# The mean of ctx summed on ScalarE, one-hot columns built ahead of the minimum, and x2 transposed into three PSUM banks

**Profile.** The page is one execution under the profiler, slowest core; times in us unless marked ns, Lnnn a source line. Parts: engine busy times, 40 slices in busy tenths (PEclk is TensorE's granted clock), DMA queues, the critical chain, the costliest instruction groups (busy, mean ns, idle before and its releaser), DMA issues.

```text
span 52.9 us, 991 instructions; the slowest of 8 cores (52.4 to 52.9 us)
## 1 busy us (share of the span) xinstructions
PE 47.6 (90%) x242; PEld 28.9 (55%) x242; DVE 33.9 (64%) x75; ACT 21.8 (41%) x43; POOL 20.8 (39%) x51
## 2 busy tenths in 40 slices
PE   1999889889999999799999999999999999999700
PEld 1767768573565755143352455263368788888400
DVE  0006777799657999779799999998395770010420
ACT  0901956550643698364392537199310004002000
POOL 3797189920469906857001962008062000000000
PEclk9999999999999999999999999999999999999999
DMA  0293899899930000000000000000000000000041
GB/s 0 65 333 101 170 298 241 223 310 285 291 142 0 19 0 0 0 0 6 0 0 0 0 0 0 0 0 0 12 0 0 0 0 0 0 0 0 0 145 53
DMA packets 1589, 3.57 MB, mean 67 GB/s; under 512 B 176, under 2 KB 816, under 8 KB 1456
## 3 DMA queue, kind: packets, MB, share of 16 engines
q1 hardware_dynamic: 1440, 3.44, 23.3%
q10 hardware_dynamic: 144, 0.07, 0.4%
HBM read 3.25 MB, written 0.26 MB: 66 GB/s over the span
## 4 chain that ended last, share of the span: by engine, by line
PE 76%; DMA 6%; DVE 5%; issue 4%; POOL 1%; ACT 1%; DVEq 1%; ACTq 0%; POOLq 0%
PE psum L703 38%; PE psum L724 18%; DMA ctx<-ctx_in 6%; PE psum L676 4%; PE psum L665 3%; DVE stats L355 3%; PE psum L718 2%; PE psum L757 2%; PE psum L672 2%; PE psum L785 2%; PE psum L711 1%; PE psum L769 1%; PE psum L837 1%; ACT x2T L581 1%; PE psum L803 1%
## 5 line engine op out<-in xcount | busy, mean ns | idle before, releaser
L703 PE MATMUL psum<-w,x2T 128*128 128x512 f32 (+2 forms) x48 | 21.6, 567 | 0.2 <-ACT x2T L581 0.2
L703 PEld LDWEIGHTS psum<-w,x2T 128*128 128x128 f32 x48 | 8.1, 189 | 7.2 <-issue 6.6
L409 DVE SCALAR_TENSOR_TENSOR w<-words,psum 128x512 f32<-128x512 uint8 (+1 forms) x19 | 10.9, 622 | 1.2 <-PE psum L676 0.7
L724 PE MATMUL psum<-w_down,hiddenT 128*128 128x266 f32 (+1 forms) x40 | 9.5, 386 | 0.0
L724 PEld LDWEIGHTS psum<-w_down,hiddenT 128*128 128x128 f32 x40 | 7.3, 190 | 1.8 <-issue 0.7
L417 DVE SCALAR_TENSOR_TENSOR w_down<-down_words,psum 128x512 f32<-128x512 uint8 (+1 forms) x9 | 5.6, 684 | 2.1 <-PE psum L672 2.0
L565 ACT ACTIVATE pool_scales<-psum 128x512 f32<-128x512 f32 (+1 forms) x7 | 4.0, 578 | 5.8 <-PE psum L676 4.8
L271 POOL TENSOR_TENSOR w<-pool_words,pool_scales 128x512 f32<-128x512 bf16 (+1 forms) x5 | 5.5, 1103 | 2.2 <-ACT pool_scales L565 1.7
L274 POOL TENSOR_TENSOR w_down<-pool_words,pool_scales 128x512 f32<-128x512 bf16 x2 | 2.3, 1162 | 5.5 <-ACT pool_scales L565 5.5
L657 PE MATMUL psum<-const-bfloat16-1.0 128*128 128x256 bf16 x14 | 3.1, 418 | 1.1 <-PEq L101 1.1
L593 ACT ACTIVATE hiddenT<-psum 128x512 f32<-128x512 f32 (+1 forms) x3 | 1.7, 562 | 5.2 <-PE psum L718 5.2
(11 more groups left out here) (117 smaller groups left out, 66.3 us busy)
## 6 DMA issues: line engine op xcount, KB each, us to landing
words<-words_in SPq DMA_DIRECT2D x2, 512.0 KB, 6.7
down_words<-down_in SPq DMA_DIRECT2D x1, 1024.0 KB, 10.1
words<-words_in SPq DMA_DIRECT2D x1, 352.0 KB, 4.1
ctx<-ctx_in SPq DMA_DIRECT2D x1, 256.0 KB, 3.1
x<-x_in SPq DMA_DIRECT2D x1, 256.0 KB, 3.0
table_words<-tables_in SPq DMA_DIRECT2D x1, 130.5 KB, 3.1
zq<-zeros_in SPq DMA_DIRECT2D x1, 128.0 KB, 4.5
out<-y SPq DMA_DIRECT2D x1, 128.0 KB, 1.9
```

What stands on the lines that cost most here:

```text
L409: dve.scalar_tensor_tensor(out=w_gu[c][gu][:, t, 0:WIDTH[c]], in0=byte(words[c][:, gu, :], t), scalar=-CENTRE, in1=gather_bank(n)[:, 0:WID ...
L703: mm = pe.matmul(psum[:, acc_bank[c][gu], 0:width], x2T[:, t, :], w_gu[c][gu][:, t, 0:width], start=(t == 0), stop=(t == KT - 1), skip_gro ...
L724: return pe.matmul(down_ps[half][:, 0:width], hiddenT[:, i, :] if stationary is None else stationary, w_down[:, i, at:at + width], start=( ...
```

**Starting point.**

| what | before |
|---|---|
| time, median of 3 (lowest to highest) | 54.54 us (54.38 to 54.73) |
| the profiled execution's own time / its span | 54.46 us / 52.9 us |
| TensorE busy | 47.6 us, 90% |
| VectorE / ScalarE / GpSimd busy | 33.9 / 21.8 / 20.8 us |
| chain that ended last, whole span | PE 76%, DMA 6%, DVE 5%, issue 4% |
| value products in that chain | from 10.36, 0.66 us; first projection from 11.63 |
| x_neg of x (ScalarE, 128x512 f32) | from 6.51, 0.73 us |
| minimum over the scores (VectorE) | from 7.89, 0.35 us |
| one-hot columns (VectorE) | from 8.17, 0.71 us |
| exponential (ScalarE) | from 8.76, 0.39 us, then an accumulator read of 0.19 us |
| x load: issued, to landing | 1.5 us, 3.0 us |

**Task.**

```python
def layernorm(x):
    return (x - mean(x)) / sqrt(var(x) + 1e-5)

sim = einsum('ncs,nds->ncd', ctx, layernorm(x))  * 128 ** -0.5
x = x + tanh(g_xattn) * einsum('ncd,ncs->nds', softmax(sim, axis=1), ctx)
W[k, n] = scales[g_idx[k], n] * (w4[k, n] - (z4[g_idx[k], n] + 1))   # gate, up: 512 x 1376; down: 1376 x 512
h = silu(layernorm(x) @ Wg) * (layernorm(x) @ Wu)
x = x + tanh(g_ffn) * (h @ Wd)
```

**Modification.** The mean of ctx leaves VectorE's statistics: ScalarE copies ctx times 1/512 into a spare tile and accumulates the row sum, as its first work once ctx is there. VectorE builds the one-hot columns before the minimum and does the copy of the turned columns that ScalarE did. On TensorE the turn of the one-hots goes ahead of the turns of x; x's second quarter is turned after the first gather, into a bank that the gather's fourth tile shares. The transpose of x2 lies in three banks, of one, one and two quarters, and is copied in three pieces. Declarations and renumbered indices are left out of the diff.

```diff
+        x2T_bank = [psum[:, 0, 0:P], psum[:, 7, D - P:D], psum[:, 1, 0:2 * P]]
+        x2T_ps = [x2T_bank[0], x2T_bank[1], x2T_bank[2][:, 0:P], x2T_bank[2][:, P:2 * P]]
...
 # GpSimd
+            pool.wait_ge(ctx_mean_made, 1)
+            pool.tensor_scalar(ctx_neg[:, :], ctx[:, :], -1.0, ctx_mean, ALU.mult, ALU.add).then_inc(ctx_centred, 1)
...
 # VectorE, weight(n)
+                    if n == 3:
+                        dve.wait_ge(x2T_copied, 2)
...
-            dve.wait_ge(ctx_loaded, 16)
-            bn_stats(0, ctx[:, :])
+            dve.wait_ge(x_loaded, 16)
+            bn_stats(0, x[:, :])
             bn_aggr(0)
-            dve.wait_ge(x_loaded, 16)
-            bn_stats(1, x[:, :])
-            bn_aggr(1)
...
             group_step(2)
+            one_hots()
 
             dve.wait_ge(scored, 1)
             dve.wait_ge(pool_ln1, 2)
             dve.tensor_scalar(scored_neg[:, :], score_ps, score_scale, None, ALU.mult, ALU.min, accum_out=exp_bias).then_inc(bias_made, 1)
-            one_hots()
+            dve.wait_ge(hot_turned, 1)
+            dve.tensor_copy(pick_gu[:, :, :], pick_gu_ps.rearrange("p (m k) -> p m k", m=2)).then_inc(pick_copied, 1)
...
 # ScalarE
+            act.wait_ge(ctx_loaded, 16)
+            act.activation(ctx_spare[:, :], ctx[:, :], ACT.Copy, scale=1.0 / D, accum_out=ctx_mean).then_inc(ctx_mean_made, 1)
             for half in range(2):
                 act.wait_ge(ctx_turned, half + 1)
...
-            act.wait_ge(hot_turned, 1)
-            act.activation(pick_gu[:, :, :], pick_gu_ps.rearrange("p (m k) -> p m k", m=2), ACT.Copy).then_inc(pick_copied, 1)
             copy_table(1)
-            copy_x2T(0)
-            copy_x2T(1)
+            copy_x2T(0, 1)
+            copy_x2T(1, 1)
+            copy_x2T(2, 2)
...
 # TensorE
+            def turn_centred(t):
+                pe.matmul(x2T_ps[t], x_neg[:, t * P:(t + 1) * P], ident[:, :], start=(t < 3), stop=False, skip_group_check=True)
...
-            pe.wait_ge(moments_made, 1)
-            pe.matmul(spread_ps, moments[:, 0, 0:1].broadcast_to([P, P]), ident[:, :], start=True, stop=True).then_inc(spread, 1)
+            pe.wait_ge(ctx_mean_made, 1)
+            pe.matmul(spread_ps, ctx_mean.broadcast_to([P, P]), ident[:, :], start=True, stop=True).then_inc(spread, 1)
...
             turn_tables((0,))
             turn_tables((1,))
+            pe.wait_ge(hot_made, 1)
+            for gu in range(2):
+                mm = pe.transpose(pick_gu_ps[:, gu * P:(gu + 1) * P], hot_gu[:, gu, :, :].rearrange("p t r -> p (t r)"), ident_b[:, :])
+            mm.then_inc(hot_turned, 1)
             pe.wait_ge(x_centred, 1)
-            for t in range(KT):
-                pe.matmul(x2T_ps[t // 2][:, t % 2 * P:(t % 2 + 1) * P], x_neg[:, t * P:(t + 1) * P], ident[:, :], start=(t % 2 == 0), stop=False,
-                          skip_group_check=True)
-                if t == 1: ...
+            for t in (0, 2, 3):
+                turn_centred(t)
+            pe.wait_ge(table_copied, 1)
             pe.wait_ge(pick_copied, 1)
             gather_group(0)
+            turn_centred(1)
             pe.wait_ge(ctx_centred, 1)
             pe.wait_ge(probs_made, 1)
             for t in range(KT):
+                mm = pe.matmul(x2T_ps[t], ctx_neg[:, t * P:(t + 1) * P], probs[:, :], start=False, stop=True, skip_group_check=True)
+                if t != 2:
                     mm.then_inc(x2T_made, 1)
...
             pe.wait_ge(x2T_copied, 1)
             project(0)
+            pe.wait_ge(x2T_copied, 2)
             project(1)
             gather_group(1)
-            pe.wait_ge(x2T_copied, 2)
+            pe.wait_ge(x2T_copied, 3)
             project(2)
```

More of the change, by code:

```diff
@@ L151, in build_program @@
         ctxT, xT, x2T = (sb(n, [P, KT, P], F32) for n in ("ctxT", "xT", "x2T"))
+        ctx_spare = sb("ctx_spare", [P, D], BF16)
         ctx_means = sb("ctx_means", [P, P], F32)
@@ L156, in build_program @@
         x2 = sb("x2", [P, D], F32)
-        stats = sb("stats", [P, 3, 6], F32)
-        moments = sb("moments", [P, 3, 2], F32)
+        stats = sb("stats", [P, 2, 6], F32)
+        moments = sb("moments", [P, 2, 2], F32)
         small = sb("small", [P, 16], F32)
@@ L169, in build_program @@
         y = sb("y", [P, D], F32)
-        half_pow, veps1, score_scale, exp_bias, exp_sum, exp_inv, veps2, rstd2, tanh_scale, h_scale, tanh_half = (small[:, n:n + 1] for n in range(11))
+        half_pow, veps1, score_scale, exp_bias, exp_sum, exp_inv, veps2, rstd2, tanh_scale, h_scale, tanh_half, ctx_mean = (small[:, n:n + 1] for n in range(12))
         psum = stack.enter_context(nc.psum_tensor("psum", [P, 8, D], F32))
@@ L177, in build_program @@
         spread_ps = psum[:, 3, D - P:D]
-        x2T_ps = [psum[:, half, 0:2 * P] for half in range(2)]
+        x2T_bank = [psum[:, 0, 0:P], psum[:, 7, D - P:D], psum[:, 1, 0:2 * P]]
+        x2T_ps = [x2T_bank[0], x2T_bank[1], x2T_bank[2][:, 0:P], x2T_bank[2][:, P:2 * P]]
         halves = [psum[:, bank].bitcast(BF16).rearrange("p (s n) -> p s n", s=2) for bank in range(6)]
@@ L230, in build_program @@
             "unpacked", "gathered", "w_formed", "pool_words_centred", "pool_scales_copied", "pool_formed"))
-        (stats_made, moments_made, pool_ln1, pool_ln2, x_centred, ctx_centred, spread, means_copied) = (sem(n) for n in (
-            "stats_made", "moments_made", "pool_ln1", "pool_ln2", "x_centred", "ctx_centred", "spread", "means_copied"))
+        (ctx_mean_made, stats_made, moments_made, pool_ln1, pool_ln2, x_centred, ctx_centred, spread, means_copied) = (sem(n) for n in (
+            "ctx_mean_made", "stats_made", "moments_made", "pool_ln1", "pool_ln2", "x_centred", "ctx_centred", "spread", "means_copied"))
         (x_turned, ctx_turned, xT_copied, ctxT_copied, scored, bias_made, exp_made, inv_made, probs_made, valued,
@@ L289, in _ @@
             pool.memset(hidden[:, 2, SPARE:P], 0.0).then_inc(hidden_cleared, 1)
-            pool.wait_ge(moments_made, 2)
-            pool.tensor_scalar(veps1, moments[:, 1, 1:2], EPS, float(P), ALU.add, ALU.mult).then_inc(pool_ln1, 1)
+            pool.wait_ge(moments_made, 1)
+            pool.tensor_scalar(veps1, moments[:, 0, 1:2], EPS, float(P), ALU.add, ALU.mult).then_inc(pool_ln1, 1)
             pool.wait_ge(pool_ln1, 1)
@@ L301, in _ @@
             pool.tensor_copy(gu_rows(1, short_units), four_times(high_half(scale_left[:, short_cols]), GI)).then_inc(short_placed, 1)
-            pool.tensor_scalar(ctx_neg[:, :], ctx[:, :], -1.0, moments[:, 0, 0:1], ALU.mult, ALU.add).then_inc(ctx_centred, 1)
+            pool.wait_ge(ctx_mean_made, 1)
+            pool.tensor_scalar(ctx_neg[:, :], ctx[:, :], -1.0, ctx_mean, ALU.mult, ALU.add).then_inc(ctx_centred, 1)
             for n, source in enumerate((scales, scale_left)):
@@ L335, in _ @@
             form(1)
-            pool.wait_ge(moments_made, 3)
-            pool.tensor_scalar(veps2, moments[:, 2, 1:2], EPS, 1.0, ALU.add, ALU.mult).then_inc(pool_ln2, 1)
+            pool.wait_ge(moments_made, 2)
+            pool.tensor_scalar(veps2, moments[:, 1, 1:2], EPS, 1.0, ALU.add, ALU.mult).then_inc(pool_ln2, 1)
             pool.wait_ge(pool_ln2, 1)
@@ L461, in last_quarter @@
                 dve.tensor_tensor(y[:, lo:lo + P], down_ps[1][:, quarter * P:(quarter + 1) * P], x2[:, lo:lo + P], ALU.add).then_inc(y_made, 1)
-            dve.wait_ge(ctx_loaded, 16)
-            bn_stats(0, ctx[:, :])
+            dve.wait_ge(x_loaded, 16)
+            bn_stats(0, x[:, :])
             bn_aggr(0)
-            dve.wait_ge(x_loaded, 16)
-            bn_stats(1, x[:, :])
-            bn_aggr(1)
-            dve.wait_ge(moments_made, 2)
+            dve.wait_ge(moments_made, 1)
             dve.wait_ge(ident_d_made, 1)
-            dve.tensor_scalar(mean_diag[:, :], ident_d[:, :], moments[:, 1, 0:1], None, ALU.mult).then_inc(mean_diag_made, 1)
+            dve.tensor_scalar(mean_diag[:, :], ident_d[:, :], moments[:, 0, 0:1], None, ALU.mult).then_inc(mean_diag_made, 1)
             dve.wait_ge(tables_loaded, 16)
@@ L483, in _ @@
             dve.tensor_scalar(scored_neg[:, :], score_ps, score_scale, None, ALU.mult, ALU.min, accum_out=exp_bias).then_inc(bias_made, 1)
-            one_hots()
+            dve.wait_ge(hot_turned, 1)
+            dve.tensor_copy(pick_gu[:, :, :], pick_gu_ps.rearrange("p (m k) -> p m k", m=2)).then_inc(pick_copied, 1)
+            dve.wait_ge(tanhs_made, 1)
             dve.wait_ge(exp_made, 1)
@@ L487, in _ @@
             dve.wait_ge(inv_made, 1)
-            dve.wait_ge(tanhs_made, 1)
             dve.tensor_scalar(probs[:, :], probs[:, :], exp_inv, tanhs[:, 0:1], ALU.mult, ALU.mult).then_inc(probs_made, 1)
@@ L502, in _ @@
             dve.wait_ge(x2_made, 1)
-            bn_stats(2, x2[:, :])
-            bn_aggr(2)
+            bn_stats(1, x2[:, :])
+            bn_aggr(1)
             weight(8)
@@ L577, in centre_words, with copy_x2T @@
```

(15 more changed lines are left out.)

**Outcome.** The kernel now needs 0.53% less time.

| | before | after |
|---|---|---|
| time, median of 22 runs each | 54.48 us | 54.20 us |
| ratio after to before, 95% interval | | 0.9947, 0.993 to 0.9964 |
| span of the fastest / median / slowest core, mean over runs | 52.34 / 52.69 / 52.99 us (68 runs) | 51.85 / 52.29 / 52.70 us (22 runs) |
| profiled execution: spans of the 8 cores | 52.4 to 52.9 us | 51.6 to 52.7 us |
| first projection starts, median core (slowest core) of the profile | 11.53 (11.63) us | 10.96 (11.65) us |

Times are medians of all runs; ratios and spans leave out the runs in the chip's slower state. The spans of before are from the 68 runs beside the experiments. In both kernels the time is 1.53 to 1.54 us above the slowest core's span, so the time follows the slowest core. The change makes it faster by about 0.5%: it gained 0.29 us (52.99 - 52.70), while the median core gained 0.40 and the fastest 0.49.

The account below looks back on a forecast made before the run. From about 10 us on the last chain is nearly all TensorE, so an earlier first projection should reach the end. Value products 0.4 us earlier and another 0.15 at the projection sum to 0.5: 54.0 us, range 53.7 to 54.5.

Parts of the forecast that it names:

- the stretch: Up to the first projection: it would start near 11.1 us instead of 11.63, and the gain should reach the end.
- ScalarE's sum was to fit before the transposed copies: ScalarE, idle before its ctx copies at 5.11 us: a ctx sum from 4.3 ends near 5.1, fits or costs up to 0.1.
- x's statistics 0.6 us earlier: VectorE: without ctx's statistics (0.69 us) ahead, those of x, at 5.21 us before, can start some 0.6 us earlier.
- One-hots by 7.75, ahead of the scores: VectorE: the one-hot columns (0.71 us) should end near 7.75 us, before the scores.
- Gather at 9.35 and value products at 9.95: TensorE: scale gather at 9.35 us instead of 10.03, value products at about 9.95 against 10.36: 0.4 us.
- The split copy worth 0.15 us: x2's first quarter is copied while the other three run; first projection near 11.1 us instead of 11.63, another 0.15.
- The scale tables "then come in time": TensorE awaited the scale tables for 0.26 us; with x's statistics some 0.6 us earlier they come in time.
- the way to slower that the forecast named: x's statistics don't move, one-hots hold the minimum back 0.45 us, ScalarE's sum delays transposed copies: 54.8 us; slower by over 1%: 0.07.
- GpSimd's zero parts move by 0.25 us and have room: GpSimd's zero parts move by only about 0.25 us, but their consumers have room for that.

**Why the prediction was right on the stretch and half a step off in the time.**

The forecast was 0.5 us, from 54.54 to 54.0 us; measured were 54.20 us and a ratio of 0.9947 (0.993 to 0.9964), about 0.29 us, inside the stated range of 53.7 to 54.5. The main cause of the gain: the stretch up to the first projection, which TensorE's later work follows almost without a break, got shorter, by 0.57 us on the median core of the profile (11.53 to 10.96 us) and by 0.40 us in the median core's span over all runs. The scale gather no longer waits for the copy of the picks (0.23 us on every core before, nothing after), and x2 is copied in smaller pieces.

The time gained only about half of the forecast. 0.1 us of the 0.5 is missing on the median core already. Another 0.11 us is missing because the slowest of the eight cores, which the time follows, fell further behind the median one: 0.41 us instead of 0.30. In the profile that core waited for the scale tables, which the changed order needs earlier. With the first words held back until the tables had landed, and loaded gate half first, the distance was 0.29 us again, the median core gained 0.50 and the slowest 0.47, and the kernel took 54.04 us, ratio 0.9914 (0.989 to 0.9938). That interval overlaps the one of the change alone a little, and the edit was not tried on the kernel before, so late tables are the likely cause of what was missing and not a settled one.

- **ScalarE's sum was to fit before the transposed copies: right.** On core 1 it took 0.63 us from 4.11 and an accumulator read of 0.19 us from 4.64, and the copies start at 4.92. On the median core they start 0.82 us after the issue of the words, which waits for ctx, in both kernels. The sum alone, put into the kernel before, gave a ratio of 0.9974 (0.995 to 0.9998).
- **x's statistics 0.6 us earlier: 0.39 us on the median core** (5.13 to 4.74): on every core they now wait for x to land, and start at 4.59 to 4.95 us. The forecast took x's landing, 4.5 us, from one core.
- **One-hots by 7.75, ahead of the scores: right in time** (7.76 on the median core), **but not ahead of the scores everywhere.** On three of eight cores they hold the minimum back, by 0.24, 0.24 and 0.75 us; before, they stood behind it. On the median core the minimum begins at 7.83, as it did before: there none of the gain comes through the minimum, and its room is used up.
- **Gather at 9.35 and value products at 9.95: a little better**, 9.00 and 9.86 on the median core. The products now come right behind the probabilities, which are scaled from 9.36 to 9.71 on core 1, with the products at 9.85; on two other cores the trace shows TensorE waiting for them, 0.35 and 0.16 us.
- **The split copy worth 0.15 us: it was worth more.** From the value products to the first projection it takes 1.10 instead of 1.34 us. With the two halves put back, it took 1.31 us and the time was 54.45 us, ratio 0.9994 (0.9969 to 1.0018), an interval that does not meet that of the whole change, so this part is needed for the gain. A core with late tables gets it too (1.10 us on the slowest), which may be why taking it away cost nearly the whole gain in the time.
- **The scale tables "then come in time": this step failed.** The forecast had x's earlier statistics bring the tables' turn on TensorE forward, and took the landing times of one core in one execution. On core 1 TensorE still waited 0.31 us for that turn. After the change VectorE is ready for the tables at about 6.2 us instead of 6.5, and the minimum stands behind the one-hots that are made from them. On the slowest core of the profile the tables landed 4.7 us after issue; VectorE waited 0.75 us, the minimum began at 8.54 us, and the first projection at 11.65 us, no earlier than on the slowest core before. That is the way to slower that the forecast named, one-hots holding the minimum back, by another door: not x's statistics, but the tables. Its price, 54.8 us, looks too high: with ctx's mean put back on VectorE the minimum began 0.48 us or more behind what its scores allowed on six cores (two of them with late tables as well), and the kernel took 54.34 us. In the kernel with only the sum moved, where the one-hots stand behind the minimum, tables that landed as late (4.7 us) left the minimum at 7.75 us.
- **GpSimd's zero parts move by 0.25 us and have room: right.** They begin 0.3 us earlier on core 1 (13.9 instead of 14.2), and from the first projection to the end a core takes 41.06 us, against 41.21 before.

What stays open: which traffic makes one core's tables late. With the words held only until x had landed, the tables still took 4.9 us on one core; but there the words started at about 4.5 us, well before the tables landed at 6.9, so this does not tell a core's own words from the other cores' loads. In the two profiles with the words held until the tables had landed, the tables took at most 4.2 us.

**What to carry to other kernels.**

Where the time is that of the slowest of several cores, read the landing times of the early loads on all of them before moving work up to a load: the gain of the median core is not the gain of the time. Work that is put ahead of another step on one engine brings its own inputs into that step's path; look which of them lands last, and how much that varies. When a forward move has used up a load's slack, try letting the loads behind it wait and loading first the part that is wanted first; here that gave 54.04 us, while starting one more load at once cost 2.9%.

**What the runs showed of the hardware.**

- Three loads issued 0.44 and 0.47 us apart land in a different pattern on every core and run: the tables' 130.5 KB, third in the queue, took 2.9 to 5.0 us to land in the nine profiles with this order. The latest ones (4.7 us and more) stand on cores whose ctx landed early (2.6 to 2.8 us after issue). Starting the tables on a second queue at the same time moved ctx from 2.95 to 3.65 us on the median core.
- With the tables on the second queue, TensorE on one core ran no matmul from 4.2 to 5.6 us, since its opening matmuls on constants had ended and ctx was not there; from 7.4 to 9.9 its granted clock was 0.50, the lower of the two levels (1.2 GHz). The granted clock does not tell all: core 7, with nearly the same gap, shows 1.00 in the same stretch, yet its eight score matmuls took 2.03 us against 2.05 on core 3 and 1.11 to 1.13 on the six other cores. In the kernel before, the four turns of ctx took 0.63 us on core 3 and 1.09 on core 0, with 1.00 shown on both.

```profile
4.20:5.60 1.40, 0.00 (x0) 0.00 (x0) 0.00 (x0) 0.00 (x0) 0.71 (x3) 1.00 0.54 204
...
7.40:9.90 2.50, 2.44 (x12) 2.41 (x13) 1.59 (x7) 1.06 (x4) 2.05 (x6) 0.50 0.98 197
...
7.40:9.90 2.50, 2.50 (x13) 2.44 (x12) 1.59 (x7) 1.49 (x5) 2.18 (x6) 1.00 1.03 310
```

These are two of the stretches of core 3 in that run, and the second of them on core 7: the window, its length, busy time and instructions of PE, PEld, DVE, ACT and POOL, the granted clock, the DMA share and GB/s.

- VectorE's scaling of the probabilities took 0.54 and 0.56 us on cores 4 and 0 of the changed kernel, where a GpSimd subtraction of 0.44 and 0.45 us began within 0.02 us of it. On the six other cores, where it began beside a GpSimd copy, it took 0.34 to 0.35. On core 4 the value products waited 0.35 us for it:

```profile
9.55 0.54 DVE L493 TENSOR_SCALAR probs<-probs,small,tanhs 128x128 f32<-128x128 f32 x1
9.56 0.44 POOL L313 TENSOR_TENSOR to_turn<-scale_left 128x160 bf16<-128x160 f32 x1
...
10.24 1.02 PE L777 MATMUL psum<-probs,ctx_neg 128*128 128x128 f32 x7 [0.35 <-DVE probs L493]
```

The Trainium skill, page "GPSIMD Engine Reference", section "Key points", says that GpSimd shares its interfaces to SBUF, the on-chip memory, with VectorE and that some VectorE instructions contend there; these rows fit it, though no run here took the GpSimd work away.
